# A cross-attention and mixture-of-experts kernel: the routed experts placed between two shared chunks, the last residual rows added by DMA, one-hot tables in rows, and wider mask and value matmuls

### What does this kernel compute?

```python
# x, ctx: 64 x 64 x 128 float32 (4096 tokens); mask: 64 x 64; 16 heads of 8
x = x + attention(layernorm(x), ctx, ctx, mask, Wq, Wk, Wv, Wo)
h = layernorm(layernorm(x)) * ln_g + ln_b
logits = h @ Wr                                    # 7 routed experts
top_vals, top_idx = top_k(logits, 2); gates = softmax(top_vals)
pos = position of each choice within its expert    # cumulative sum of one-hots
keep = pos < 366                                   # capacity
xe[expert, pos] = h[token]                         # 7 x 366 slots
ye = (silu(xe @ W1) * (xe @ W3)) @ W2              # 128 -> 512 -> 128, per expert
routed = sum over a token's two choices of gate * keep * ye[expert, pos]
shared = (silu(h @ W1s) * (h @ W3s)) @ W2s
out = x + routed + shared
```

### Which lines change?

- Units now run in the order chunks 0 to 5, experts 0 to 6, chunks 6 and 7, in place of chunks 0 to 7, experts 0 to 6. The table is filled in slots 17 to 21.
- Chunks 5, 6 and 7: the residual rows are stored to the output before the feed-forward, and the shared result is copied out and added there by a GpSimd DMA with an add. The last unit's down-projection uses four banks.
- The lane one-hots of the table are laid out with the 128 lanes next to each other, built by one operation per column of the table, the even parts on GpSimd and the odd ones on VectorE.
- The mask enters the scores by 8 matmuls of 64 rows in place of 16 of 32; the values are weighed by 16 matmuls with 64 columns of weights in place of 32 with 32.
- Normalising of chunks 0 and 1 moves to GpSimd inside the attention pipeline; the token scales of tiles 24 to 31 move from VectorE to GpSimd.

```diff
-        lane = sb("lane", [P, P, LC], BF16)
-        blocks = sb("blocks", [P, NB, LC], BF16)
-        at_lane = sb("at_lane", [P, 2, P, LC], BF16)
-        at_block = sb("at_block", [P, NB, LC], BF16)
-        carried = sb("carried", [P, 2, VALS, NB, LC], BF16)
+        lane_row = sb("lane_row", [P, P], BF16)
+        block_row = sb("block_row", [P, NB], BF16)
+        LANES = 6
+        at_lane = shared_room[:, 0:LANES * LC * P // 2].bitcast(BF16).rearrange("p (a c n) -> p a c n", a=LANES, c=LC)
+        at_block = sb("at_block", [P, CT, NB], BF16)
+        carried = sb("carried", [P, PARTS, LC, VALS, NB], BF16)
...
-        COUNT_SLOT = 10
-        TABLE_SLOT = 18
-        FIRST_GATHER_SLOT = 30
+        COUNT_SLOT = 8
+        TABLE_SLOTS = {17: (0,), 18: (1,), 19: (2, 3), 20: (4, 5), 21: (6, 7)}
+        AHEAD = 4
+        FIRST_ADDED = 5
...
+        EARLY = 6
+        LATE = EARLY + E
+        UNITS = NC + E
+
+        def is_expert(n):
+            return EARLY <= n < LATE
+
+        def chunk_of(n):
+            return n if n < EARLY else n - E
+
+        def tiles_of(n):
+            return EB if is_expert(n) else CH
+
+        def weights_of(n):
+            return min(max(n - EARLY + 1, 0), E + 1)
+
+        def down_count(units):
+            return sum(tiles_of(n) for n in range(units))
...
-            with sp.Fori(0, NC, 1) as c:
+            for c in range(FIRST_ADDED, NC):
+                sp.wait_ge(x1_ready, (c + 1) * CH)
+                sp.dma_start(out_tiles[:, c * CH:(c + 1) * CH, :], x_sb[:, c * CH:(c + 1) * CH, :]).then_inc(x1_stored, 16)
+            for c in range(FIRST_ADDED):
                 sp.wait_ge(summed, c + 1)
-                sp.dma_start(out_tiles[:, bass.ds(c * CH, CH), :], x_sb[:, bass.ds(c * CH, CH), :]).then_inc(out_stored, 16)
+                sp.dma_start(out_tiles[:, c * CH:(c + 1) * CH, :], x_sb[:, c * CH:(c + 1) * CH, :]).then_inc(out_stored, 16)
             sp.wait_ge(scattered, 16 * EB * E)
+            sp.wait_ge(added, 16 * (NC - FIRST_ADDED))
...
-                if 0 <= i - NT + 4 < 4:
-                    token_scale(0, SPLIT, i - NT + 4)
+                if i in (NT - 4, NT - 3):
+                    for part in range(2):
+                        token_scale(0, SPLIT, 2 * (i - NT + 4) + part)
+                if i in (NT - 2, NT - 1):
+                    normalise_chunk(i - NT + 2)
...
+            for part in range(4):
+                token_scale(SPLIT, NT, part)
             normalise_chunk(5)
             lower_unit(1)
             normalise_chunk(7)
-            for n in range(2, NC):
+            for n in range(2, EARLY):
                 lower_unit(n)
 
+
+            pool.wait_ge(slots_located, 1)
+
+            def place_lanes(part):
+                at_least(pool, tabled, part - LANES + 1)
+                for ct in range(part * LC, (part + 1) * LC):
+                    ins = pool.tensor_scalar(at_lane[:, part % LANES, ct % LC, :], lane_row[:, :], lo[:, ct:ct + 1],
+                                             None, ALU.is_equal)
+                ins.then_inc(lanes_placed, 1)
+
+            place_lanes(0)
+            place_lanes(2)
+            place_lanes(4)
+            place_lanes(6)
...
+            for e in range(AHEAD):
+                gather(e)
+
+            pool.wait_ge(x1_stored, 16 * (NC - FIRST_ADDED))
+            pool.wait_ge(out_stored, 16 * (FIRST_ADDED + 1))
             for e in range(E):
-                gather(e)
-
-            pool.wait_ge(out_stored, 16 * (NC + 1))
-            for e in range(E):
+                if e + AHEAD < E:
+                    gather(e + AHEAD)
                 at_least(pool, scattered, 16 * EB * e)
                 for k in range(EB):
                     s = e * EB + k
                     pool.wait_ge(ye_ready, s + 1)
                     pool.indirect_dma_start(out, bass.IndirectOffsetOnAxis(ap=to_row[:, s:s + 1].bitcast(U32), axis=0),
                                             ye[:, e % 2, k, :], None, compute_op=ALU.add).then_inc(scattered, 16)
+            pool.wait_ge(scattered, 16 * EB * E)
+            for c in range(FIRST_ADDED, NC):
+                pool.wait_ge(summed, c + 1)
+                pool.dma_start(out_tiles[:, c * CH:(c + 1) * CH, :], x_sb[:, c * CH:(c + 1) * CH, :],
+                               accum_op=ALU.add).then_inc(added, 16)
...
-                for c in range(2):
-                    for b in range(2):
-                        for g in range(G):
-                            rows = slice(g * 32, (g + 1) * 32)
-                            pe.matmul(bank[g][b * S:(b + 1) * S, 0:J * S], row_select[rows, c, :],
-                                      mask_bias[rows, c, :].unsqueeze(1).to_broadcast([32, J, S]),
-                                      start=(c == 0), stop=False, tile_position=(g * 32, b * S))
+                for b in range(2):
+                    for g in range(G):
+                        rows = slice(g % 2 * S, (g % 2 + 1) * S)
+                        pe.matmul(bank[g][b * S:(b + 1) * S, 0:J * S], row_select[rows, :],
+                                  mask_bias[rows, :].unsqueeze(1).to_broadcast([S, J, S]),
+                                  start=True, stop=False, tile_position=(g % 2 * S, b * S))
...
-                    for quarter in range(4):
-                        rows = slice(quarter * 32, (quarter + 1) * 32)
+                    for b in range(2):
+                        rows = slice(b * S, (b + 1) * S)
                         ins = pe.matmul(bank[6][rows, pair * W:(pair + 1) * W], probs_t[:, pair, rows],
-                                        v_block[:, slot, quarter // 2, pair, :, :].rearrange("p a d -> p (a d)"),
-                                        start=True, stop=True, tile_position=(0, quarter * 32))
+                                        v_block[:, slot, b, pair, :, :].rearrange("p a d -> p (a d)"),
+                                        start=True, stop=True, tile_position=(0, b * S))
...
+                if part % 2 == 0:
+                    pe.wait_ge(lanes_placed, part // 2 + 1)
                 for ct in range(part * LC, (part + 1) * LC):
-                    half = ct // LC % 2
-                    ins = pe.matmul(bank[6][:, 0:VALS * NB], at_lane[:, half, :, ct % LC],
-                                    carried[:, half, :, :, ct % LC].rearrange("p v n -> p (v n)"),
+                    ins = pe.matmul(bank[6][:, 0:VALS * NB], at_lane[:, part % LANES, ct % LC, :],
+                                    carried[:, part % PARTS, ct % LC, :, :].rearrange("p v n -> p (v n)"),
                                     start=(ct == 0), stop=(ct == CT - 1))
...
+            transpose_slots(0)
             pe.wait_ge(experts_loaded, 48 * E)
             for e in range(E):
                 for f in range(FB):
-                    up(NC + e, f)
+                    up(EARLY + e, f)
                     if e == 0:
-                        down(NC - 1, f, E, CH)
+                        down(EARLY - 1, f)
                     elif f:
-                        down(NC + e - 1, f - 1, e - 1, EB)
+                        down(EARLY + e - 1, f - 1)
                     if f == 1 and e + 1 < E:
                         transpose_slots(e + 1)
-
-            n = NC + E - 1
+            for n in range(LATE, UNITS):
+                for f in range(FB):
+                    up(n, f)
+                    if n > LATE:
+                        down(n - 1, f)
+                    elif f:
+                        down(n - 1, f - 1)
...
+            for n in range(1, UNITS):
+
+                when = FB if n + 1 == EARLY else 2 if is_expert(n + 1) else 1
                 for f in range(FB):
-                    if f == when + 1 and n + 1 < NC + E:
+                    if f == when + 1 and n + 1 < UNITS:
                         split_unit(n + 1)
                     silu_slot(n, f)
-                    if f == 0 and NC <= n + 1 < NC + E:
-                        split_weights(n + 2 - NC)
+                    if f == 0 and EARLY <= n + 1 <= LATE:
+                        split_weights(n + 2 - EARLY)
+                if n + 1 == EARLY:
+                    split_unit(EARLY)
...
+            def place_lanes(part):
+                at_least(dve, tabled, part - LANES + 1)
+                for ct in range(part * LC, (part + 1) * LC):
+                    dve.tensor_scalar(at_lane[:, part % LANES, ct % LC, :], lane_row[:, :], lo[:, ct:ct + 1], None,
+                                      ALU.is_equal)
+
             def carry_values(part):
-                w, half = slice(part * LC, (part + 1) * LC), part % 2
-                at_least(dve, tabled, part - 1)
-                at_least(dve, carried_ready, part)
-                dve.tensor_tensor(at_lane[:, half, :, :], lane[:, :, :],
-                                  lo_b[:, w].unsqueeze(1).to_broadcast([P, P, LC]), ALU.is_equal)
-                then(dve.tensor_tensor(at_block[:, :, :], blocks[:, :, :],
```

(112 more changed lines are left out.)

144 lines of the change are left out of this document (66 added, 78 removed).

### What does the profiler show before the change?

How to read it: one execution, slowest core, us unless ns; L and a number is a source line. 1 busy time by engine, 2 the same in 40 slices (tenths; PEclk the granted TensorE clock), 3 DMA queues, 4 the chain that set the end, 5 groups by cost and what they waited for, 6 DMA issues and landing times.

```text
span 323.7 us, 11935 instructions
## 1 busy us (share of the span) xinstructions
PE 277.1 (86%) x4969; PEld 235.2 (73%) x4969; DVE 225.5 (70%) x514; ACT 156.9 (48%) x309; POOL 141.7 (44%) x281
## 2 busy tenths in 40 slices
PE   3598988999998988976699999999999999999700
PEld 2477776777876777755477887788888999999700
DVE  4859887999988877893586848975546676666200
ACT  3168666777777766884552253212124434443100
POOL 6445444455544444570151011101017778655564
PEclk9969999999999999999599999999999999999955
DMA  7911333233333330001222011101002323223222
GB/s 203 282 41 36 101 102 96 83 103 109 114 97 91 85 90 15 4 17 55 67 82 62 2 32 32 34 0 32 22 14 74 85 82 47 28 25 34 26 24 24
DMA packets 26822, 20.66 MB, mean 64 GB/s; under 512 B 2496, under 2 KB 23744, under 8 KB 26768
## 3 DMA queue, kind: packets, MB, share of 16 engines
q1 hardware_dynamic: 23072, 17.14, 18.4%
q0 software_dynamic: 3696, 2.76, 6.6%
HBM read 14.25 MB, written 5.64 MB: 61 GB/s over the span
## 4 chain that ended last, share of the span: by engine, by line
PE 62%; DVE 11%; issue 10%; DMA 7%; POOL 5%; ACT 3%; POOLq 1%; SPq 0%; DVEq 0%; ACTq 0%
PE turned_probs L584 10%; PE turned_probs L713 8%; PE bank L599 7%; DMA out_rows<-ye,to_row 5%; PE scores L694 5%; PE scores L576 5%; PE scores L696 4%; PE scores L695 4%; POOL out_rows L533 4%; PE bank L671 4%; PE scores L570 4%; PE bank L554 3%; PE bank L615 2%; PE bank L550 2%; DVE gated L1177 2%
## 5 line engine op out<-in xcount | busy, mean ns | idle before, releaser
L870 ACT ACTIVATE silu<-scores 128x512 f32<-128x512 f32 (+1 forms) x60 | 32.4, 540 | 87.2 <-PE scores L696 83.3
L1177 DVE TENSOR_TENSOR gated<-silu,scores 128x512 f32<-128x512 f32 (+1 forms) x60 | 36.9, 615 | 34.4 <-ACT silu L870 31.4
L462 POOL TENSOR_TENSOR k_masked<-qk,slot_mask 128x512 f32<-128x512 f32 x32 | 33.3, 1042 | 57.6 <-issue 42.1
L694 PE MATMUL scores<-unit_parts,w_high 128*128 128x512 f32 (+1 forms) x120 | 49.3, 411 | 5.0 <-DVE unit_parts L1031 3.8
L958 DVE TENSOR_REDUCE row_max<-scores 128x16 f32<-128x1024 f32 x32 | 39.2, 1224 | 16.3 <-PE scores L576 15.9
L789 ACT ACTIVATE probs_t<-turned_probs 128x1024 f32<-128x1024 f32 x32 | 32.8, 1024 | 35.1 <-PE turned_probs L584 35.1
L713 PEld LDWEIGHTS turned_probs<-w_sb,gated 128*128 128x128 f32 x352 | 45.4, 191 | 4.0 <-DVE gated L1177 2.1
L713 PE MATMUL turned_probs<-w_sb,gated 128*128 128x128 f32 x352 | 46.7, 275 | 0.5 <-DVE gated L1177 0.4
L696 PE MATMUL scores<-unit_parts,w_low 128*128 128x512 f32 (+1 forms) x120 | 44.0, 367 | 0.0
L695 PE MATMUL scores<-unit_parts,w_high 128*128 128x512 f32 (+1 forms) x120 | 44.0, 366 | 0.0
L533 POOL DMA_INDIRECT out_rows<-ye,to_row x21 | 32.7, 1558 | 17.3 <-DMA out_rows<-ye,to_row 12.7
(11 more groups left out here) (181 smaller groups left out, 477.2 us busy)
## 6 DMA issues: line engine op xcount, KB each, us to landing
w_sb<-in_w SPq DMA_DIRECT2D x21, 256.0 KB, 2.8
xc_t<-in_turned SPq DMA_DIRECT2D x32, 128.0 KB, 2.2
normed<-t_sb SPq DMA_DIRECT2D x8, 256.0 KB, 2.4
out_rows<-x_sb SPq DMA_DIRECT2D x8, 256.0 KB, 2.3
x_sb<-in_x SPq DMA_DIRECT2D x2, 256.0 KB, 4.1
x_sb<-in_x SPq DMA_DIRECT2D x1, 512.0 KB, 5.1
shared_room<-normed,from_row POOLq DMA_INDIRECT x21, 2.6
out_rows<-ye,to_row POOLq DMA_INDIRECT x21, 3.3
```

The costliest lines, as they stand in the source:

```text
L462: pool.tensor_tensor(k_masked[:, par, :, :], qk[:, par, 1, :].unsqueeze(1).to_broadcast([P, J, P]), slot_mask[:, :].unsqueeze(2).to_broadc ...
L694: pe.matmul(into, w_high[:, m % 2, k, columns], high, start=True, stop=False)
L1177: dve.tensor_tensor(gated[:, n % 2, f, 0:width], silu[:, f % 2, 0:width], bank[2 * (f % 2) + 1][:, 0:width], ALU.mult).then_inc(gated_read ...
```

### How fast was the old version?

| What | Value |
|---|---|
| Median of three | 322.36 us |
| Profiled execution, its own time | 325.46 us |
| Its span | 323.7 us |
| TensorE (PE) busy | 277.1 us, 86% |
| VectorE (DVE) busy | 225.5 us, 70% |
| ScalarE (ACT) busy | 156.9 us, 48% |
| GpSimd (POOL) busy | 141.7 us, 44% |
| PE and DVE busy between 40 and 100 us (attention) | 56.32 and 52.91 of 60 us |
| PE busy between 100 and 168 us | 55.52 of 68 us |
| PE busy between 220 and 280 us | 60.00 of 60 us |
| PE busy between 300 and 324 us | 5.58 us |
| One gather DMA on POOL, and its landing | 1.01 us, 2.6 us |
| One scatter DMA on POOL, and its landing | 1.56 us, 3.3 us |
| Scale, split, lower the slots of one expert | 0.67, 0.51, 0.53 us |

### Did it help?

Change in run time: +2.4%.

The changed kernel took 330.84 us (median of four, 329.11 to 331.53), against 322.65 us for the kernel before (median of four): a ratio of 1.0241, 95% interval 1.0181 to 1.03. It is 8.2 us slower. A ratio compares the faster executions of the two kernels, since some executions of each run a per cent or two longer, so it can differ a little from the ratio of the medians. The two profiled spans differ by 4.8 us (328.5 against 323.7): the profiled run of before was 2.8 us over its median, that of the changed kernel 0.6 us under its own.

The account below looks back on a forecast made before the run. The prediction took TensorE to bound most of the kernel, and the chain of serialised scatters its end. It summed 322.4 - 10 - 6 + 11 - 5 - 2 = 310.4, so 310 us, range 302 to 318.

Parts of the forecast that it names:

- the wait before the experts: Table filling, reading, gathering and first lowering before the experts: a loss of 10 us, plus 1 to 2 us if clock falls.
- attention: In attention, weighing the values with half the instructions saves 0.15 us a tile, 5 us in all, no more.
- the start: Before the first chunk: the moved normalising saves about 2 us.
- the table's matmuls: Table matmuls, 1.55 us in each of eight slots, 12.4 us in all: contiguous one-hots halve them, gain 6 us.
- the first wait: In slot 17: the first part of GpSimd's lanes holds TensorE by about 5 us.
- The end: After TensorE's last matmul: two shared chunks hide the scatters, 18.1 us becomes an estimated 8 us, gain 10 us.
- the late start: GpSimd can begin its lanes only after lowering unit 5 (1.32 us), whose high part ScalarE makes in slot 18.
- the open gather: Before the experts, table read (about 2.5 us) and gather (about 5.6 us) have only 4.5 us of slots hiding them.
- the values' weighing: In attention, 0.8 us a tile: half the instructions may save 0.15 us a tile, 5 us in all.

### Why was the prediction wrong?

Forecast was 310 us, 302 to 318, and faster. The kernel took 330.8 us against 322.7 us. The forecast had 12 us of gain, the two profiles show 5 us of loss. Of the 17 us between, some 14 are the wait before the experts and 5 are attention and the start; the table's matmuls give 2 back. A slower kernel was forecast only if GpSimd's lanes took twice as long and the adds 12 us, at 326 us. Neither came in full (0.70 us for 0.457, and 10.3 us), and the time still passed it.

**The main cause.** The table of expert slots comes too late, and TensorE stands still for it. GpSimd, which builds half of its lane one-hots, cannot begin before it has lowered unit 5 (formed the low part of the sixth chunk's input), 5.9 us after the slots are located. TensorE then waits 8.1 us in slot 17, the first of the slots (one up-projection and one down-projection tile each) that fill the table, and VectorE, whose gates hang on TensorE, idles 7.1 us with its own half undone. With that one lowering moved to VectorE and nothing else, the kernel took 324.9 us, a ratio of 1.0016 to the kernel before in place of 1.0241: the first wait fell to 2.3 us, though the last lane was done only 1.1 us sooner. Some 14 us of waits for the table, the gather and the first expert's lowering stayed, and no run took them all away.

**The wait before the experts (forecast a loss of 10 us, and 1 to 2 us for the clock).** This is the step that failed most. Its own terms (5 + 2.5 + 5.6 - 4.5 + 2.5) come to 11 us and not 10, which is small beside the rest. The forecast named the late start, the first wait (about 5 us) and the open gather, but took the last lane's time as the end of the matter: GpSimd's last lane was done at 228.6 us, the table only at 235.2 us, since VectorE's parts came later still. From the end of slot 17 (204.6 us) to the first expert's matmul (246.0 us) are 41.4 us, for six slots of 2.26 us and 8 x 0.57 us of table matmuls, 18.1 us: the loss is 23.3 us. Of it, 18.2 us are waits (8.1 for GpSimd, 4.4 for VectorE's values, 3.6 for the gather, 2.1 for the lowering) and 3 x 1.6 = 4.8 us are three slots of 3.9 us at half clock in place of 2.26 us. Two sizes were off: a lane takes GpSimd 0.70 us and not 0.457 us as taken from a float32 normalising, and VectorE's values rose from 0.72 us to 1.18 us a part. The lanes cost VectorE more too: 1.39 us a part in rows, in eight instructions, where the strided ones took one of 0.69 us. What was missing is the ring: TensorE's wait holds ScalarE's activation (it idled 11.4 us), that holds VectorE's gate, and the gate stands ahead of VectorE's next part. Three engines that each work in order lost more than any one of them was late. With all lanes on VectorE the kernel took 331.3 us, since the ring was then bound by VectorE (9.0 us of waits); with the one-hots strided as before, all built by VectorE, and the table in its new slots it took 329.2 us: 1.0 us of waits for the table, and 8.6 us more of matmuls.

**The end (forecast a gain of 10 us).** The size was right, the reason only half. TensorE's end to the span's end went from 18.1 us to 8.5 us. But the forecast had the scatters hidden behind two chunks, and they are not: 21 of them, in groups of three one behind another, take 58 us from the first start to the last landing, and the last lands 1.8 us before the end of TensorE's last matmul. There are two chains of nearly equal length. With the experts after seven chunks and not six TensorE ended 6.2 us earlier and the time did not fall (332.0 us). In the chain of scatters the ledger of the two profiles is: the first starts 9.9 us earlier (260.4 against 270.3), they end only 5.5 us earlier (318.2 against 323.7), since six gathers now stand between the first three groups (these start 10.5 and 9.5 us apart, before 7.4 and 7.7), and 10.3 us of adds follow where nothing followed; 10.3 - 5.5 = 4.8 us, the difference of the spans. With the experts after all eight chunks again, no rows added by DMA and the old drain, but the table as late, the kernel took 330.4 us, a ratio of 1.0209, so these parts changed nothing in sum.

**The table's matmuls (forecast a gain of 6 us).** Right, and more: 1.55 us a part became 0.57 us, 7.8 us in all. With the one-hots strided again the 64 matmuls took 13.3 us of TensorE in place of 4.7. The Trainium skill gives a reason that fits, in "SBUF — State Buffer", Door 1: memory is read in lines of 16 bytes, and each access that crosses to a new line pays a penalty. With neighbours eight bf16 values apart every value is on a new line; contiguous, every eighth is. The runs show the cost of the stride, not that this is its reason.

**Attention (forecast a gain of 5 us).** The term for the values' weighing was wrong in sign. Half the instructions do not halve the time: 16 matmuls with 64 columns of weights took 1.04 us a tile, 32 with 32 columns 0.67 us. The short pauses of TensorE did go (60.00 us busy of 60, before 56.32), and that paid for it exactly, so attention gained nothing: the last tile's probabilities began to be turned at 146.7 us, before the change at 146.8 us. With the values weighed by 32 matmuls again the kernel took 327.4 us (ratio 1.0059), so the wide ones cost some 3 to 6 us by the times; the trace shows 2.0 us of it, up to the end of attention.
**The start (forecast a gain of 2 us).** The first up-projection came at 153.3 us and not at 156.6 us, but at the end of slot 17 the gain of everything so far was 2.2 us (204.6 against 206.8), where the attention and the start had been given 7 us.

The sum of TensorE's path, by the profiles: -2.2 (to slot 17) - 7.8 (table matmuls) + 23.3 (waits and half clock) + 1.4 (experts and last chunks, the first two slots at half clock) - 9.6 (the end) = +5.1 us, against 4.8 us of span. The other 3.4 us of the measured 8.2 us are the distances of the two profiled runs from their medians, 2.8 us for the kernel before and 0.6 us for the changed one; where in them they lie was not found. Moving unit 5's lowering and restoring the narrow value matmuls were each tried alone and not together.

### What carries over to other kernels?

When an engine that works in order gets a new task, look at what stands ahead of it in its queue: here one lowering of 1.3 us, waiting for another engine, held back the start of 32 short instructions by 5.9 us and the whole kernel with them. Price a stage that is moved forward by the time its inputs are ready, not by the work it holds, and follow a wait once around the ring of engines before putting a number to it. Where two chains end close together, a gain on one of them is worth nothing until the other is shorter: here TensorE's end moved by 6 us and the time did not.

### What did the runs show of the hardware?

- A comparison of 128x128 bf16 took GpSimd 0.59 us at least and 0.70 us in the mean, and VectorE 1.39 us for eight, 0.17 us each. With the lowering moved, when VectorE was busier beside it, GpSimd took 0.81 us in the mean; the reason was not found. The Trainium skill, "GPSIMD Engine Reference", Engine selection, calls work with one input roughly at line rate on GpSimd; here it is some four times slower than on VectorE, and the measurement decides.
- An add of 256 KB into DRAM by a GpSimd DMA took 4.5 us to land alone and 5.5 us in the median of three issued together, a plain store of as much 2.3 us in the kernel before. The three adds, issued within 4.0 us, ended 10.3 us after the first was issued.
- The values of one table part, 840 bf16 elements on VectorE, took 0.72 us in the mean with the eight table columns innermost (0.60 us in most) and 1.18 us with the 21 blocks innermost (1.03 us in most), the operand from the gates then being repeated along the inner dimension.
